# GpSimd's power writes into the staging rows; in the last pass ScalarE copies the experts' weights out of SBUF by register

## What was changed

In `spreads` the power writes into the staging rows themselves: the leaving group's inverse spreads to column RS of its rows, the entering group's to a new column RA (the rows are now 133 words apart in SBUF; 132 of them are scattered as before). Where a step has both, one power writes both through an access pattern of two strides. The two halves of `mv` are now taken in turn by groups of five, and the copy, `rstd` and the semaphore `rstdC` are gone; VectorE's `logits` waits for the power. In the last pass SyncE fetches no weights and `vpd` is gone. ScalarE reads the table's expert number (now times 161, the words of one expert) into registers for eight tiles at a time and copies each tile's 128x161 weights from `vt` to `vq`, one quad ahead; TensorE waits for these copies.

```diff
...
 DUMMY = (NB[0] // 2 * REGION, NB[1] // 2 * REGION)
 ROW = 132
 WLO, WHI, RS, ID = 128, 129, 130, 131
+RA = ROW
 NOWHERE = 1 << 20
 EW = H0 + 2
 PW = 2 * EW
...
 OF_TILE = [(j, t - a) for j, (a, k) in enumerate(TWOS) for t in range(a, a + k)]
 NX, NS, ND = 7, 10, 4
+HALF = NS // 2
 BATCH = ([(0, 2), (2, 2)] + [(4 * b, 4) for b in range(1, NG // 4 - 1)] + [(NG - 4, 2), (NG - 2, 2)],
...
         xs1 = nc.dram_tensor("xs1", [DUMMY[1] + P, ROW], F32, kind="Internal").ap()
         xs = (xs0, xs1)
         x2d = nc.dram_tensor("x2d", [NTOK, XW], F32, kind="Internal").ap()
-        vpd = nc.dram_tensor("vpd", [E1 * P, VW], F32, kind="Internal").ap()
         wpd = nc.dram_tensor("wpd", [NB[0] * P, PW], F32, kind="Internal").ap()
         orow = out.rearrange("g t f -> (g t) f")
         xg = (x.rearrange("(n g) t f -> n t g f", g=G), x2d.rearrange("(n g t) f -> n t g f", g=G, t=P))
...
         xT = sb("xT", [P, T])
         x1T = sb("x1T", [P, T])
         st = {k: sb(f"st{k}", [P, G, 6]) for k in "AC"}
         mv = sb("mv", [P, 2, G, 2])
         ve = sb("ve", [P, 2 * G])
-        rstd = [sb(f"rstd{s}", [P, 2 * G]) for s in range(2)]
         hg = [sb(f"hg{s}", [P, T]) for s in range(3)]
         nmax = sb("nmax", [P, G])
         nm = sb("nm", [P, G])
...
         ee = sb("ee", [P, G, P])
         rl = sb("rl", [P, G, P])
         qq = sb("qq", [P, G, P])
-        stag = [sb(f"stag{s}", [P, G, ROW]) for s in range(NS)]
+        staged = sb("staged", [P, NS, G, ROW + 1])
+        stag = [staged[:, s, :, :] for s in range(NS)]
         lgb = sb("lgb", [P, 2 * G * E1])
         lg = sb("lg", [P, 2 * G * E1])
         la = sb("la", [P, 2 * G * E1])
...
                         sp.dma_start(wpd[k * P:(k + 1) * P, h * EW:(h + 1) * EW],
                                      w1c[:, pairs[k][h], :]).then_inc(sem("wpd"), 16)
-            sp.wait_ge(sem("v2_in"), 16 * 3)
-            sp.wait_ge(sem("spare"), 6)
-            sp.dma_start(vpd.rearrange("(e p) c -> p e c", p=P), vt[:, :, :]).then_inc(sem("vpd"), 16)
             fills(0, 0)
             scattered(0)
...
                 load(n)
             fills(1, 0)
             scattered(1)
-            sp.wait_ge(sem("vpd"), 16)
             sp.wait_ge(sem("table"), 2)
             for t in range(NTILE[1]):
                 j, q = divmod(t, 4)
...
                     sp.wait_ge(sem(f"stored{(j - NXQ) % NOQ}"), 16 * G * ((j - NXQ) // NOQ + 1))
                 if t % 8 == 0:
                     row = column(mybir.EngineType.SP, 1, 0, t, DUMMY[1])
-                    wrow = column(mybir.EngineType.SP, 1, 1, t, (E1 - 1) * P)
                 sp.dma_start(xq[j % NXQ][:, q, :], xs1[bass.ds(row[t % 8], P), :]).then_inc(sem(f"xq_in{j % NXQ}"), 16)
-                if q == 0:
-                    after(sp, "yq", j - NVQ)
-                sp.dma_start(vq[j % NVQ][:, q, :], vpd[bass.ds(wrow[t % 8], P), :]).then_inc(sem(f"vq_in{j % NVQ}"), 16)
             for s in range(NOQ):
                 uses = sum(1 for j in range(QUADS) if j % NOQ == s)
                 sp.wait_ge(sem(f"stored{s}"), 16 * G * uses)
...
             pool.affine_select(out=ident[:, :], in_=ident[:, :], compare_op=ALU.not_equal, fill=1.0, base=0,
                                pattern=[[-1, P]], channel_multiplier=1).then_inc(sem("ident"), 1)
             pool.memset(neghalf[:, :], -0.5)
-            pool.memset(eps[:, :, 0:G], EPS)
-            pool.memset(eps[:, 0, G:], EPS * EPS / (1.0 + EPS))
-            pool.memset(eps[:, 1, G:], EPS)
+            for h in range(2):
+                pool.memset(eps[:, h, h * G:(h + 1) * G], EPS)
+                pool.memset(eps[:, h, (1 - h) * G:(2 - h) * G], EPS * EPS / (1.0 + EPS))
+            pool.memset(eps1[:, :], EPS)
             pool.iota(revi[:, :], pattern=[[-1, E1]], base=E1, channel_multiplier=0)
             pool.iota(iotai[:, :], pattern=[[1, E1 + 1]], base=0, channel_multiplier=0)
             pool.iota(tcoli[:, :], pattern=[[P, 2]], base=0, channel_multiplier=1)
...
             def spreads(l, i):
                 n = l * NG + i
-                e = n
-                c = slice(0 if l == 0 and i < NG else G, 2 * G if i >= 5 else G)
-                if l == 0 and i < NG:
+                h = n // HALF % 2
+                enters, leaves = l == 0 and i < NG, i >= 5
+                if enters:
                     after(pool, "momentsA", n)
                     after(pool, "xn_g", n - 2)
-                if i >= 5:
-                    after(pool, "momentsC", n - 5)
-                    after(pool, "rstdC", n - 6)
-                after(pool, "rstd", e - 1)
-                pool.tensor_tensor(ve[:, c], mv[:, :, :, :].rearrange("p k g v -> p (k g) v")[:, c, 1],
-                                   eps[:, l, c], ALU.add).then_inc(sem("var_eps"), 1)
-                after(pool, "var_eps", e)
-                pool.tensor_tensor(rstd[e % 2][:, c], ve[:, c], neghalf[:, c], ALU.pow).then_inc(sem("rstd"), 1)
-                if i >= 5:
+                if leaves:
                     m = n - 5
                     s = m % NS
+                    after(pool, "momentsC", m)
                     if m >= NS:
                         pool.wait_ge(sem(f"scattered{s}"), 16 * G * (m // NS))
-                    after(pool, "rstd", e)
-                    pool.tensor_copy(stag[s][:, :, RS], rstd[e % 2][:, G:]).then_inc(sem("rstdC"), 1)
+                after(pool, "rstd", n - 1)
+                own = slice(0, 2 * G) if enters and leaves else slice(h * G, (h + 1) * G) if enters else slice((1 - h) * G, (2 - h) * G)
+                e = eps[:, h, own] if l == 0 else eps1[:, :]
+                pool.tensor_tensor(ve[:, own], mv[:, :, :, :].rearrange("p k g v -> p (k g) v")[:, own, 1], e,
+                                   ALU.add).then_inc(sem("var_eps"), 1)
+                after(pool, "var_eps", n)
+                if enters and leaves:
+                    both = staged[:, n % HALF:n % HALF + HALF + 1:HALF, :, RS]
+                    (whole, half, row) = both.ap
+                    to = bass.AP(tensor=both.tensor, offset=both.offset + (RA - RS) * (1 - h),
+                                 ap=[list(whole), [half[0] + (RA - RS) * (2 * h - 1), 2], list(row)])
+                    pool.tensor_tensor(to, ve[:, :].rearrange("p (h g) -> p h g", h=2),
+                                       neghalf[:, :].rearrange("p (h g) -> p h g", h=2), ALU.pow).then_inc(sem("rstd"), 1)
+                else:
+                    to = stag[n % NS][:, :, RA] if enters else stag[s][:, :, RS]
+                    pool.tensor_tensor(to, ve[:, own], neghalf[:, own], ALU.pow).then_inc(sem("rstd"), 1)
+                if leaves:
                     pool.iota(stag[s][:, :, ID].bitcast(I32), pattern=[[P, G]], base=T * (i - 5),
                               channel_multiplier=1).then_inc(sem("ids"), 1)
...
                 for q in (2 * half, 2 * half + 1):
                     c = (n - ORDER[b][0]) * G + q
                     pool.indirect_dma_start(out=xs[l], out_offset=bass.IndirectOffsetOnAxis(ap=dst[b % ND][:, c:c + 1], axis=0),
-                                            in_=stag[s][:, q, :], in_offset=None).then_inc(sem(f"scattered{s}"), 16)
+                                            in_=stag[s][:, q, 0:ROW], in_offset=None).then_inc(sem(f"scattered{s}"), 16)
             def graph_layer(l):
...
                 l, g = divmod(n, NG)
                 if k == "A":
                     after(dve, "var_eps", n - 1)
-                elif n:
+                else:
                     after(dve, "var_eps", n + 4)
                 for q in range(G):
                     last = dve.bn_stats(st[k][:, q, :], src[:, q, 0:P])
                 link(last)
                 for q in range(G):
-                    last = dve.bn_aggr(mv[:, "AC".index(k), q, :], st[k][:, q, :])
+                    last = dve.bn_aggr(mv[:, n // HALF % 2, q, :], st[k][:, q, :])
                 last.then_inc(sem(f"moments{k}"), 1)
             dve.wait_ge(sem("x_in0"), 16)
...
                 E = (E0, E1)[n // NG]
                 g, k = ORDER[OF_GROUP[n]]
                 after(dve, "lg_ps", n)
-                after(dve, "rstdC", n)
+                after(dve, "rstd", n + 5)
                 o = (n - g) * G
                 dve.tensor_tensor(ge3(lgb, k, E)[:, o:o + G, :], SM[:, LOGITS[n // NG]:LOGITS[n // NG] + G * E].rearrange("p (g e) -> p g e", g=G),
                                   stag[n % NS][:, :, RS:RS + 1].broadcast_to([P, G, E]), ALU.mult).then_inc(sem("lg"), 1)
...
                 link(dve.tensor_scalar(ta[:, :], bk[:, :], float(B), float(DUMMY[l]), ALU.is_equal, ALU.mult))
                 dve.tensor_tensor(tabf[l][:, 0, :], ta[:, :], tb[:, :], ALU.add)
                 link(dve.tensor_scalar(bk[:, :], bk[:, :], B - 1.0, None, ALU.min))
-                last = dve.tensor_scalar(tabf[l][:, 1, :], bk[:, :], float(P), None, ALU.mult)
```

(21 more changed lines are left out.)

## The program it belongs to

```python
x = x + gnn0(layernorm(x), adj, L0_gnn_W, L0_gnn_a)
x = x + ffn0(layernorm(x), gamma, beta, Wr, br, W1, b1, W2, b2)      # 8 experts, top 2
x = x + gnn1(layernorm(x), adj, L1_gnn_W, L1_gnn_a)
x = x + ffn1(layernorm(x), router_w, router_b, W1, b1, W2, b2)       # the last pass

def layernorm(x, eps=1e-5):
    return (x - mean(x)) / sqrt(var(x) + eps)

def ffn1(x, router_w, router_b, W1, b1, W2, b2):    # E = 32, H = 32, D = 128
    idx = argmax(x @ router_w.T + router_b, axis=-1)
    h = relu(einsum('nd,ndh->nh', x, W1[idx]) + b1[idx])
    return relu(einsum('nh,nhd->nd', h, W2[idx]) + b2[idx])
```

## The kernel as it stood

| | |
|---|---|
| median of 3 runs | 1277.58 us (1276.91 to 1281.9) |
| profiled execution, its span | 1274.13 us, 1272.3 us |
| busy over the span: TensorE, VectorE, ScalarE, GpSimd | 993.1, 726.4, 688.6, 787.9 us |
| the 40 us from 1120 us: TensorE, VectorE, ScalarE, GpSimd | 27.3, 7.7, 9.0, 25.2 us, TensorE's granted clock 0.54 |
| GpSimd's copy into `stag` (line 434) | 64 times, median 188 ns |
| ScalarE's exponential of 128x128 (line 908) | 256 times, mean 403 ns |
| GpSimd between two stores issued back to back in the last pass | 0.98 us busy, then 0.30 us idle |
| bytes fetched for one tile in the last pass | xq 66.0 KB, vq 80.5 KB |

### Profiler output for the unedited kernel

One profiled execution on the slowest core, in us unless ns is written; L12 is line 12 of the kernel. 1 busy time (PEld: TensorE's weight loads), 2 busy tenths in 40 slices (PEclk: granted clock), 3 DMA queues, 4 the chain that ended last, 5 costly groups with the idle time before them and its releaser, 6 DMA issues.

```text
span 1272.3 us, 27471 instructions
## 1 busy us (share of the span) xinstructions
PE 993.1 (78%) x7093; PEld 877.0 (69%) x7093; DVE 726.4 (57%) x3251; ACT 688.6 (54%) x2248; POOL 787.9 (62%) x1012
## 2 busy tenths in 40 slices
PE   5888888873079999999997699888861477778764
PEld 4677777762079999999997588787850355556543
DVE  4898899887046666666665278778873121222221
ACT  4989888871035555555553698888840122222221
POOL 3355687777626666666677037777776166566656
PEclk9989899885589999999999799999985555555555
DMA  9133322422267666766672212222212444454441
GB/s 190 59 93 118 120 83 68 117 59 62 77 178 187 188 185 184 181 185 186 178 191 72 59 52 69 79 75 71 65 37 85 129 128 131 130 133 131 131 115 24
DMA packets 173479, 146.58 MB, mean 115 GB/s; under 512 B 29010, under 2 KB 144572, under 8 KB 173328
## 3 DMA queue, kind: packets, MB, share of 16 engines
q1 hardware_dynamic: 151024, 108.72, 33.4%
q0 software_dynamic: 18272, 34.21, 8.0%
q10 hardware_dynamic: 4032, 1.89, 0.5%
HBM read 96.34 MB, written 52.25 MB: 117 GB/s over the span
## 4 chain that ended last, share of the span: by engine, by line
PE 36%; issue 17%; DVE 15%; POOL 12%; another core or an unknown queue 8%; SPq 6%; ACT 3%; DMA 1%; POOLq 0%; DVEq 0%; ACTq 0%
PE bank L1147 12%; PE bank L1132 10%; POOL xs L445 7%; POOL rstd L427 3%; SPq L298 2%; PE bank L1024 2%; PE bank L1163 2%; PE bank L1041 2%; DVE stC L502 2%; DVE xnq L863 2%; PE bank L1144 1%; SPq L383 1%; PE bank L1124 1%; PE bank L1053 1%
## 5 line engine op out<-in xcount | busy, mean ns | idle before, releaser
L445 POOL DMA_INDIRECT xs<-stag,dst x256 | 260.6, 1018 | 93.7 <-issue 85.9
L959 ACT ACTIVATE hT<-bank,wt 128x128 f32<-128x128 f32 x620 | 176.7, 368 | 178.4 <-PE bank L1147 90.9
L479 POOL DMA_INDIRECT out<-oq,xq x160 | 161.0, 1006 | 123.7 <-DVE oq L870 78.1
L472 POOL DMA_INDIRECT x2d<-ob,xi x155 | 157.1, 1013 | 87.3 <-POOL ob L469 61.0
L1147 PE MATMUL bank<-w2s,hT 128*128 x1240 | 189.7, 289 | 0.0
L1147 PEld LDWEIGHTS bank<-w2s,hT 128*128 128x128 f32 x1240 | 163.3, 192 | 3.8
L1132 PE MATMUL bank<-xnT,wt 128*128 128x128 f32 x1240 | 165.4, 277 | 0.4 <-ACT hT L959 0.4
L1132 PEld LDWEIGHTS bank<-xnT,wt 128*128 128x128 f32 x1240 | 152.2, 193 | 0.6 <-issue 0.6
L968 ACT ACTIVATE xnqT<-bank 128x512 f32<-128x512 f32 x40 | 23.9, 597 | 233.6 <-PE bank L1024 103.2
L870 DVE SCALAR_TENSOR_TENSOR oq<-bank,xq 128x512 f32<-128x512 f32 x40 | 27.7, 692 | 196.0 <-remote 122.7
L832 DVE COPY xnT<-bank 128x128 f32<-128x128 f32 x155 | 45.2, 291 | 112.6 <-PE bank L1124 69.9
(11 more groups left out here) (207 smaller groups left out, 2364.0 us busy)
## 6 DMA issues: line engine op xcount, KB each, us to landing
wt<-wpd SPq DMA_DIRECT2D x155, 258.0 KB
vq<-vpd SPq DMA_DIRECT2D x160, 80.5 KB
xq<-xs SPq DMA_DIRECT2D x160, 66.0 KB
xi<-xs SPq DMA_DIRECT2D x155, 66.0 KB
xb<-x2d SPq DMA_DIRECT2D x32, 258.0 KB
xb<-in_x SPq DMA_DIRECT2D x32, 256.0 KB
wpd<-w1c SPq DMA_DIRECT2D x56, 129.0 KB
xs<-stag,dst POOLq DMA_INDIRECT x256
```

The costliest lines, as they stand in the source:

```text
L445: pool.indirect_dma_start(out=xs[l], out_offset=bass.IndirectOffsetOnAxis(ap=dst[b % ND][:, c:c + 1], axis=0), in_=stag[s][:, q, :], in_of ...
L472: pool.indirect_dma_start(out=x2d, out_offset=bass.IndirectOffsetOnAxis(ap=xi[t % NXI][:, ID:ID + 1].bitcast(U32), axis=0), in_=ob[:, t % ...
L479: pool.indirect_dma_start(out=orow, out_offset=bass.IndirectOffsetOnAxis(ap=xq[j % NXQ][:, q, ID:ID + 1].bitcast(U32), axis=0), in_=oq[j % ...
L959: last = act.activation(hT[t % 2][:, j, :], HID[t % 2][:, j, :], ACT.Gelu, bias=wt[t % NW][:, c:c + 1])
```

## Forecast, written ahead of the run

The prediction took the return of the last pass's output stores, slowed by SyncE's fetches, as the bound. 39 quads x 1.05 = 41 us, plus 1 for the first quads, less 2 for register loads, gave 1238 us, range 1226 to 1262.

## On the chip

Run time went down by 2.5%.

The changed kernel takes 1245.46 us (median of 8 runs, 1242.28 to 1247.74); the kernel before took 1277.1 us beside it. The ratio is 0.9753, with an interval of 0.9736 to 0.9771: 31.6 us less. The profiled execution took 1244.56 us, its span is 1242.5 us.

A forecast was written before the change was run, and what follows sets the result against it.

The forecast's parts named there:

- The graph passes: Graph passes: the removed copy takes 0.19 us of GpSimd, 64 times, but GpSimd idles for VectorE's moments; gain under 1 us.
- The last pass: Last pass: without vq fetches delaying the stores' landing, the quad goes from 6.35 to about 5.3 us, 41 us in all.
- the way to the other side: Last pass: stores land slowly through their own queue, quad stays 6.35 us, ScalarE's work adds 0.3 us each: 1290 us.
- TensorE "close under GpSimd's 5.15 us": Last pass: TensorE at the low clock needs 4.9 us a quad, close under the 5.15 us of GpSimd's four stores.
- ScalarE's copies fit: Last pass: four copies take some 1.7 us a quad, perhaps 2.2 with register loads; ScalarE, busy 1.4 us a quad, has room.
- The first quads, "1 us more": Start of the last pass: the first quads, with half as many fetches to issue, give 1 us more.
- The pitch of 133 words, nothing: Staging rows in the graph passes: their new pitch is expected to bring nothing.

## Afterwards

### Why the last pass hardly moved: a standstill

The waits of the changed kernel from 1070 to 1210 us (us in total, times, longest; "remote" is a wait for which the profile names neither an engine nor a DMA):

```profile
DVE oq L878 <- remote: 60.6, 8, 9.2
ACT xnqT L988 <- remote: 42.0, 6, 9.0
POOL out L487 <- DVE oq L878: 30.2, 14, 3.5
```

A wait of 9 us in ScalarE and in VectorE at once. The timeline shows one of them:

```profile
1097.06 1.00 ACT L982 ACTIVATE vq<-vt 128x161 f32 x4
...
1104.27 0.98 POOL L487 DMA_INDIRECT out<-oq,xq  x1 [0.30 <-issue]
1107.02 0.60 ACT L988 ACTIVATE xnqT<-bank 128x512 f32<-128x512 f32 x1 [8.95 <-remote]
1107.11 0.69 DVE L878 SCALAR_TENSOR_TENSOR oq<-bank,xq 128x512 f32<-128x512 f32 x1 [9.17 <-remote]
...
1108.60 0.98 POOL L487 DMA_INDIRECT out<-oq,xq  x1 [3.35 <-DVE oq L878]
```

TensorE ends what it has by 1099.8 us, and from then to 1107 us nothing of the pipeline starts but GpSimd's stores, one each 1.29 us. When they are used up, at 1105.25 us, the others go on together at 1107.0, and GpSimd has a hole of 3.35 us. The packets of the store queue show that it isn't the landing of a store that they waited for by the program: the `oq` slot of that moment belonged to a store that had landed 19 us earlier, and in the whole pass the last packet of a quad's fourth store follows its issue by 1.8 to 2.8 us. Among the starts of the 160 stores 15 intervals are over 2.2 us, each behind 4, 8 or 12 stores; the kernel before has 20.

What the other engines do in such a time is seen best in SyncE's register moves, which touch no data (min/median/max ns, first and last):

```profile
L379 SPq MOVE xq<-xs x160: 2/29/720, 973.6 to 1196.4; - x160
```

29 ns as a rule, and up to 720 ns; SyncE's fetches come some 0.52 us apart in 68 of 159 cases and 0.7, 1.4 us or more in most of the others.

Could the fetches be the cause, or instructions that arrive late? The changed kernel's last fetch was issued at 1197.2 us, and yet VectorE and ScalarE stand once more, for over 4 us, before they go on at 1221 us:

```profile
1218.97 0.98 POOL L487 DMA_INDIRECT out<-oq,xq  x1 [0.30 <-issue]
1220.98 0.69 DVE L878 SCALAR_TENSOR_TENSOR oq<-bank,xq 128x512 f32<-128x512 f32 x1 [7.31 <-remote]
1221.75 1.11 ACT L995 ACTIVATE hqT<-bank,vq 32x128 f32<-32x128 f32 x4 [4.16 <-remote]
```

TensorE had ended what VectorE needed at 1216.3 us, and the slot's last store had landed at 1201.9 us. The queues from 1205 to 1222 us have packets of GpSimd's stores alone, in 8.8% of the DMA engines' time (the other queues, SyncE's and those that carry instructions, have none):

```profile
q0 software_dynamic: 384, 0.48, 8.8%
```

So a standstill needs neither a fetch in flight nor a full DMA engine, and no instruction is being fetched by DMA meanwhile.

### Experiments: one output store of four

The changed kernel and the kernel before, each with one store in a quad and with the counts of the waits changed to suit; three quarters of the output rows are not written. Each ran once.

```diff
-                for q in range(4):
+                for q in range(1):
...
-                        dve.wait_ge(sem(f"stored{j % NOQ}"), 16 * 4 * (j // NOQ))
+                        dve.wait_ge(sem(f"stored{j % NOQ}"), 16 * (j // NOQ))
```

> The changed kernel, with only the first of each quad's four output stores made, and the waits for them counted accordingly; three quarters of the output rows are left out. Theory now: while GpSimd issues indirect stores back to back, the instruction streams of SyncE, ScalarE, VectorE and TensorE advance only in steps of 0.7 us, the pipeline of the last pass stands, GpSimd runs out of work and idles 3 us, and so the quad takes 6.2 us. Without most of the stores SyncE's issues keep their 0.52 us and the quad falls to what TensorE needs, 4.9 us at the low clock: about 1190 us. Rival A: the steps of 0.7 us come from SyncE's own fetches or from TensorE and ScalarE working on each other; the quad stays at 6.2 us and the time at 1244 us. Rival B: only GpSimd's own issue time counts; the quad takes 5.15 us or less, but SyncE's issues still show steps of 0.7 us and more.

> The kernel before, with only the first of each quad's four output stores made, and the waits counted accordingly; three quarters of the output rows are left out. If the stores' issue holds up the other engines, this last pass too falls to TensorE's 4.9 us a quad, about 1218 us, and its quad is as long as that of the changed kernel with one store: the weight fetches cost nothing of their own. If the fetches load the DMA engines or SyncE by themselves, its quad stays above that of the changed kernel with one store, at 5.5 us or more: 1240 us.

Measured, beside 1270.17 us for the kernel before: with one store of four the changed kernel takes 1112.72 us, far under the 1190 expected, and the kernel before 1207.16 us. A quad takes 3.05 us (1102.0 - 983.1 over 39) and 4.75 us (1196.9 - 1011.6 over 39). TensorE's 4.9 us were no floor: in the changed kernel with one store its granted clock is 1.00 and it is busy 87% of the time (columns: PE, PEld, DVE, ACT, POOL busy, granted clock, DMA share, GB/s):

```profile
1000.00:1090.00 90.00, 78.65 (x577) 62.51 (x577) 37.41 (x58) 71.76 (x261) 28.19 (x29) 1.00 0.40 105
```

Rival A falls. Rival B isn't borne out either, though some of the uneven moves stay: SyncE's longest move is down from 720 to 209 ns, and 111 of 159 fetches come 0.45 to 0.6 us apart. In the kernel before with one store its moves are quite even, though it fetches twice as much:

```profile
L380 SPq MOVE xq<-xs x160: 2/29/29, 991.8 to 1186.3; - x160
```

So the stores' issue holds the others up, not the fetches. But the expectation that both would have the same quad was wrong: with one store the weight fetches do cost, 4.75 against 3.05 us. Eight fetches 0.52 us apart and a register load of 0.52 us are 4.7 us of SyncE's time, and the chain of waits from 1020 to 1180 us lies on SyncE alone. TensorE comes close behind: it is busy 88% of that stretch, at a granted clock of 0.61. The fetch queue takes 48.4% of the engines, and a store lands 2.6 us after its issue even then (the chain, the queue, and the median us from a store's issue to its landing):

```profile
by line: SPq L380 34.9%; SPq L383 33.0%; issue 21.0%; SPq L265 11.1%
...
q1 hardware_dynamic: 37159, 19.37, 48.4%
...
out<-oq,xq POOLq DMA_INDIRECT x33, 2.6
```

### Experiment: pauses between the stores

```diff
                         oob_is_err=False).then_inc(sem(f"stored{j % NOQ}"), 16)
+                    pool.wait_ge(sem("blank"), 4 * j + q)
+                    pool.memset(blank[:, :], 0.0).then_inc(sem("blank"), 1)
```

> The changed kernel with a GpSimd memset of 384 columns (about 0.4 us) behind every output store of the last pass, so that GpSimd issues a store every 1.6 us at best, 6.4 us a quad, instead of 1.29 us, 5.15 us a quad. Theory 1: what holds up the other engines is the unbroken issue of indirect stores; with the pauses their steps of 0.7 us and the holes of 3 us vanish, the quad takes 6.4 us, hardly more than the 6.3 us of the changed kernel, and the time is about 1246 us. Theory 2: each store holds the others up, paused or not, and the holes stay as they are; then the pauses add up with them, 160 x 0.3 us: 7.5 us a quad and 1290 us.

Measured, in one run: 1259.16 us, and 6.59 us a quad (1250.9 - 988.8 over 159, times 4). All four stores are made, now mostly 1.58 us apart:

```profile
L488 POOL DMA_INDIRECT out<-oq,xq x84 | 89.3, 1063 | 15.4 <-issue 15.4
...
L493 POOL MEMSET blank<- 128x384 f32 x84 | 38.2, 455 | 0.0
```

The memset took 0.455 us, more than I had reckoned, and in most quads the second store 1.33 us instead of 0.98; so the quad is 0.2 us longer than expected and the time 13 us. But the holes are gone (158 of 159 intervals lie between 1.45 and 2.2 us, where the changed kernel had 15 above), and SyncE's moves are even:

```profile
L380 SPq MOVE xq<-xs x160: 3/29/37, 974.7 to 1203.5; - x160
```

At most 37 ns where it was 720. Theory 2 would have had holes and 7.5 us a quad. The missing holes alone would not decide it, for a GpSimd that needs 6.59 us a quad gives the others more time than the 6.26 us of the changed kernel; the even moves do. VectorE now waits for a store to land, as the program has it, and no longer for "remote":

```profile
L881 DVE SCALAR_TENSOR_TENSOR oq<-bank,xq 128x512 f32<-128x512 f32 x21 | 14.5, 691 | 114.0 <-DMA out<-oq,xq 114.0
...
1070.00:1210.00 140.00, 103.16 (x418) 77.75 (x417) 27.07 (x42) 51.48 (x185) 124.59 (x168) 0.50 0.28 75
```

The second line (columns as above) has TensorE at a granted clock of 0.50 though no standstill is left, and GpSimd busy 89% of the time: a busy GpSimd by itself does not stop the others. Four stores of 1.29 us with their hole and four stores with pauses come to nearly the same quad, 6.26 and 6.59 us.

### Why the prediction had the size and not the reason

The kernel was forecast at 1238 us (1226 to 1262), faster with a chance of 0.92. It takes 1245.5 us, 31.6 us less than before where 39.6 were forecast. The main cause is a copy of 0.19 us on GpSimd, which the prediction had put at nothing: without it, and with nothing else of the change but the new `spreads`, the kernel took 20 us less. The last pass, from its first row fetch to the end, shrank from 279.3 to 268.9 us, 10.4 us, where some 40 were forecast for it. That the time fell into the range is luck: a gain that was overlooked stood in for one that did not come.

**The graph passes: the removed copy was taken as hidden, worth under 1 us.** This step failed, and it is the main cause of the outcome. The copy stood on GpSimd's path: in the steady part of the second graph pass GpSimd goes from one group to the next without waiting for VectorE's moments, and the copy with its wait for the power costs about 0.5 us in each of 31 steps (median 7.25 us before, 6.77 after; 14.2 us in all). The new `spreads` alone took the kernel from 1276.7 to 1256.5 us (ratio 0.9836); the copy put back into the changed kernel, into a tile nobody reads, costs 1.7%, some 21 us, and moves the start of the last pass from 973.6 back to 993.5 us. I had read GpSimd's idle time for VectorE's moments, 118.2 us in 17 waits over the whole kernel, as if it lay in every group. But 17 waits can't lie in 64 groups: 13 of them stand in the first 140 us and 4 between 700 and 755 us. The chain of waits from 740 to 940 us, which has 41% in GpSimd's scatters and 14% in its power, would have told it.

**The last pass: the fetches were said to delay the landing of the stores, and so to hold the slots of VectorE's output; without the weights a quad, the work on four tiles, was to fall from 6.35 to 5.3 us, 41 us in all.** The size failed with the mechanism. With ScalarE's copies alone the kernel took 1262.9 us against 1270.2 (ratio 0.9947), 7 us less. Taking the weights out of the fetches changed the quad from 6.38 to 6.26 us. In the changed kernel the last packet of a store follows its issue by 1.8 to 3.0 us. The 80.9 us that VectorE waited for something the profile calls "remote" were read as stores that hold its slots. In the changed kernel, where it still waits 60.6 us so, the one followed packet by packet was no such store: the slot had been free for 19 us. It was a standstill: while GpSimd issues indirect stores without a break, the other engines' instruction streams crawl, for up to 9 us at a time, the ready quads run out, and GpSimd then has a hole of 3 us. It happened too at 1217 to 1221 us, 20 us after the last fetch, with the stores' packets alone in the DMA queues. With one store of four the same pass takes 3.05 us a quad and the kernel 1112.7 us; with all four stores and a pause behind each, the standstills vanish, though the pauses cost as much as they give back (6.59 us a quad). I had named the first half of this as the way to the other side, that the quad stays at 6.35 us for reasons of the stores' own; the quad did stay near 6.35 us, and the kernel was faster all the same, mostly through the graph passes.

By the Trainium skill, Perfetto Trace Analysis, Summary: the profiler window per engine type, the profiler's interval for a DMA issued from GpSimd is the generation of its descriptors and hides the movement of the data. The trace agrees: 0.98 us of interval, and 2.6 us from issue to landing in the kernel before with one store. By the Trainium skill, DMA: Bandwidth & Descriptors, Anatomy of one DMA — SWDGE (gpsimd) path, the fixed cost of such a DMA is about 2.0 us; the measured landing is of that order, and nowhere near the 19 us (three quads of 6.3 us) for which an `oq` slot can stay full before VectorE has to wait for it.

**TensorE "close under GpSimd's 5.15 us".** Not a floor. Its 4.9 us a quad were read at a granted clock of about 0.5, the level of 1.2 GHz; in the changed kernel with one store of four it was granted 1.00, the level of 2.4 GHz, from 1000 to 1090 us, busy 87% of the time, and the quad took 3.05 us. What decides between the levels here stays open: in the kernel before with one store of four TensorE was busy 88% of the time and was granted 0.61, and with pauses between all four stores 74% and 0.50.

**ScalarE's copies fit.** Right: four take 1.0 us (1.7 had been reckoned from the exponentials), and ScalarE is busy 56.5 of 140 us. They aren't worthless either: with one store of four the fetched weights cost 4.75 us a quad and the copied ones 3.05. This gain, 1.7 us a quad, shows only when the stores are out of the way. How much of it is SyncE's issuing (4.7 of the 4.75 us) and how much TensorE's lower clock beside it was not separated.

**The first quads, "1 us more".** Too small: from the first row fetch to the first output store it is 19.7 us before and 14.1 after, 5.6 us less; with ScalarE's copies in place of the fetches alone it is 16.2 us.

**The pitch of 133 words, nothing.** Right: with the copy put back and the new pitch kept, the last pass starts at 993.5 us (993.0 before), and a scatter takes 0.96 us as ever.

What stays open is what GpSimd's issue and the other engines' instruction streams share. The runs show that an unbroken series at 1.29 us does it and that one at 1.58 us, with a memset in each gap, doesn't (one run each); where between the two it begins, and whether the gap must be filled by other work, was not tried.

### What to carry to other kernels

Take a chain of waits for each stage before calling an engine hidden: a total of idle time over the kernel says nothing on the stage where the engine never waits, and there a copy of 0.19 us with its semaphore cost 0.5 us in every round. Where several engines stop together and go on together, look at an instruction that touches no data, such as a register move: if that too is slow, a full buffer does not explain it, and a look at which DMA queues have packets in that stretch tells whether the fetches can. Here they could not, and fewer of them brought little. An unbroken series of indirect DMAs from GpSimd is then a suspect; leaving three of four out shows in one run what they cost the others.

### What was not expected of the hardware

GpSimd's indirect DMAs, issued back to back every 1.29 us, slowed register moves of SyncE from 29 to as much as 720 ns and stopped ScalarE and VectorE for up to 9 us; with 1.58 us from one to the next the longest move was 37 ns. It happened with no fetch in flight too, and with the DMA engines busy 8.8% of the time. TensorE's granted clock did not follow from it: 0.60 with the standstills, 0.50 without them but with all four stores, 1.00 with one store of four.
